# A graph-attention step in another order on every engine: elu beside the low half of x, scale factors before the exponential of z

### What is the reference?

```python
h = jnp.einsum('bnd,ade->bane', feat_in, W)
th = jnp.tanh(h)
attn_src = jnp.einsum('bane,aeo->bano', th, w_src)
attn_dst = jnp.einsum('bane,aeo->bano', th, w_dst)
attn = attn_src + jnp.swapaxes(attn_dst, 2, 3)
attn = jnp.where(attn >= 0, attn, LEAKY_ALPHA * attn)
attn = jnp.where(mask, jnp.float32(-999.0), attn)
attn = jax.nn.softmax(attn, axis=-1)
feat_out = jnp.einsum('banm,bame->bane', attn, h) + b
feat_out = jax.nn.elu(feat_out)
gate = jax.nn.sigmoid(feat_in @ H_w.T + H_b)
return gate * feat_out + (1.0 - gate) * feat_in
...
x = _layernorm(x + _L0_gnn_ref(x, adj, ...), axis=-1)
```

### What was edited?

The order of the step's work is changed on TensorE, ScalarE and VectorE; the operations and their sizes stay. `sum_neighbours` is split into `start_half` and `sum_head`, and the reciprocal is taken out of `gat_divide` as `invert_sums`. On TensorE gate parts, the transpose of x and two broadcasts now stand between head 5 and the second half's start, the projection of ahead moves from heads 8 to 11 to one part after each of heads 7 to 11 (two after the last), and the second broadcast for the next graph moves behind head 11. On VectorE `weigh_half(b, 1)` comes first and elu comes behind compare 9 and the low half of x. On ScalarE the score rows and the exponentials of d (`exp_gd`) come before that of z. POOL's program is not edited; its `v` and `gv` stand before elu's difference in both.

```diff
@@ PE
                                                 s_parts[:, g.p, :], start=True, stop=True)
                     last.then_inc(bcast_ready.sem, 1)
 
-                def sum_neighbours(g, i):
-
-                    h = SUM_ORDER[i]
-                    if i == 0:
+                def start_half(g, half):
+
+                    if half == 0:
+                        pe.wait_ge(gvals_ready.sem, gvals_ready.at(g))
                         pe.wait_ge(vals_ready.sem, vals_ready.at(g))
-                        pe.wait_ge(gvals_ready.sem, gvals_ready.at(g))
                         pe.wait_ge(neg_adj_ready.sem, neg_adj_ready.at(g))
-                    if i % HALF == 0:
-                        pe.wait_ge(half_read.sem, half_read.at(g, i // HALF))
-                        heads = slice(i, i + HALF)
-                        for t in range(NT):
-                            for m in range(NT):
-                                for r in range(2):
-                                    nc.tensor.matmul(sums[:, t, :, 1, :], neg_adj[:, g.p, m, t * P:(t + 1) * P],
-                                                     vals[g.p][:, r, m, heads, EV:2 * EV],
-                                                     start=(m == 0 and r == 0), stop=False, skip_group_check=True)
+                    pe.wait_ge(half_read.sem, half_read.at(g, half))
+                    heads = slice(half * HALF, (half + 1) * HALF)
+                    for t in range(NT):
+                        for m in range(NT):
+                            for r in range(2):
+                                nc.tensor.matmul(sums[:, t, :, 1, :], neg_adj[:, g.p, m, t * P:(t + 1) * P],
+                                                 vals[g.p][:, r, m, heads, EV:2 * EV],
+                                                 start=(m == 0 and r == 0), stop=False, skip_group_check=True)
+
+                def sum_head(g, h):
                     wait_weights(pe, g, h)
                     for t in range(NT):
                         for m in range(NT):
@@ -785,36 +785,68 @@
 
                 def gat_step(g):
                     n, ahead = g.next(), g.next().next()
-                    for i in range(HEADS):
-                        if i + 2 < HEADS:
-                            broadcast_scores(g, i + 2)
-                        elif exists(n):
-                            broadcast_scores(n, i + 2 - HEADS)
-                        sum_neighbours(g, i)
-                        if exists(n):
-                            if i == 0:
-                                transpose_th(n)
-                            elif i == 1:
-                                bias_values(n)
-                            elif i == 2:
-                                scores(n)
-                            elif i == 3:
-                                gate_part(n, 0, 0)
-                                gate_part(n, 0, 1)
-                            elif i == 4:
-                                relative_scores(n)
-                                gate_part(n, 0, 2)
-                            elif i == 5:
-                                gate_part(n, 1, 0)
-                                gate_part(n, 1, 1)
-                            elif i == 6:
-                                gate_part(n, 1, 2)
-                                if exists(ahead):
-                                    pe.wait_ge(gd_ready.sem, gd_ready.at(n))
-                                    transpose_x(ahead)
-                            elif i >= 8 and exists(ahead) and is_gat(ahead):
-                                for part in ((0,), (1, 2), (3, 4), (5,))[i - 8]:
-                                    values_part(ahead, part // KC, part % KC)
+                    prepare, project_ahead = exists(n), exists(ahead) and is_gat(ahead)
+                    broadcast_scores(g, 2)
+                    start_half(g, 0)
+                    broadcast_scores(g, 3)
+                    sum_head(g, 0)
+                    if prepare:
+                        transpose_th(n)
+                    broadcast_scores(g, 4)
+                    sum_head(g, 1)
+                    broadcast_scores(g, 5)
+                    if prepare:
+                        bias_values(n)
+                    sum_head(g, 2)
+                    if prepare:
+                        scores(n)
+                        gate_part(n, 0, 0)
+                    broadcast_scores(g, 6)
+                    sum_head(g, 3)
+                    if prepare:
+                        gate_part(n, 0, 1)
+                    broadcast_scores(g, 7)
+                    sum_head(g, 4)
+                    if prepare:
+                        gate_part(n, 0, 2)
+                        relative_scores(n)
+                    sum_head(g, 5)
+                    if prepare:
+                        gate_part(n, 1, 0)
+                    broadcast_scores(g, 8)
+                    if prepare:
+                        gate_part(n, 1, 1)
+                    if exists(ahead):
+                        pe.wait_ge(gd_ready.sem, gd_ready.at(n))
+                        transpose_x(ahead)
+                    broadcast_scores(g, 9)
+                    if prepare:
+                        gate_part(n, 1, 2)
+                    start_half(g, 1)
+                    broadcast_scores(g, 10)
+                    sum_head(g, 6)
+                    broadcast_scores(g, 11)
+                    sum_head(g, 7)
+                    if project_ahead:
+                        values_part(ahead, 0, 0)
+                    sum_head(g, 8)
+                    if project_ahead:
+                        values_part(ahead, 0, 1)
+                    sum_head(g, 9)
+                    if project_ahead:
+                        values_part(ahead, 0, 2)
+                    if prepare:
+                        broadcast_scores(n, 0)
+                    sum_head(g, 10)
+                    if project_ahead:
+                        values_part(ahead, 1, 0)
+                    sum_head(g, 11)
+                    if project_ahead:
+                        values_part(ahead, 1, 1)
+                    if prepare:
+                        broadcast_scores(n, 1)
+                    if project_ahead:
+                        values_part(ahead, 1, 2)
 
...
@@ ACT
                         load_mask(n)
                         keep_thT(n)
                         keep_h(n)
-                    if OFFLOADED:
-                        differences(g, OFFLOADED[0])
+                        keep_sd_hi(n)
+                    gate_scale(g)
+                    if exists(n):
+                        exp_gd(n)
                     if is_gat(b):
                         exp_z(b)
-                    gate_scale(g)
-                    if prepares_next(g):
-                        for which in (WV, WF) if g.layer + 1 == ATT else (W, H):
-                            split_weights_hi(act, g.layer + 1, which)
+                    if exists(ahead):
+                        split_hi(ahead)
                     if exists(n):
-                        keep_sd_hi(n)
+                        negate_adj(n)
+                        gate_tanh(n)
                     if exists(b) and is_att(b):
                         normalise_apply(b)
                     elif is_gat(b) and is_gat(older):
                         normalise_apply(older)
                     if exists(n):
-                        exp_gd(n)
-                        negate_adj(n)
                         keep_vals_hi(n)
-                    if exists(ahead):
-                        split_hi(ahead)
-                    if exists(n):
-                        gate_tanh(n)
-                    if OFFLOADED:
-                        differences(g, OFFLOADED[1])
-                    if exists(n):
                         keep_gvals_hi(n)
-                        add_one(g)
+                    if prepares_next(g):
+                        for which in (WV, WF) if g.layer + 1 == ATT else (W, H):
+                            split_weights_hi(act, g.layer + 1, which)
                     if exists(ahead) and is_gat(ahead):
                         tanh_h(ahead)
+                    if exists(n):
+                        add_one(g)
 
                 def keep_q(g):
 
...
@@ DVE
                     nc.vector.tensor_tensor(weighed[:, :, heads, :], weighed[:, :, heads, :], sums[:, :, :, 1, :],
                                             ALU.subtract).then_inc(half_read.sem, 1)
 
-                def gat_divide(g):
+                def invert_sums(g):
                     r = rden[:, :, :].rearrange("p t (h o) -> p t h o", o=1)
                     dve.wait_ge(half_read.sem, half_read.at(g))
                     nc.vector.reciprocal(r, weighed[:, :, :, E:EV]).then_inc(rden_ready.sem, 1)
+
+                def gat_divide(g):
+                    r = rden[:, :, :].rearrange("p t (h o) -> p t h o", o=1)
                     dve.wait_ge(rden_ready.sem, rden_ready.at(g))
```

(31 more changed lines are left out.)

### What did one profiled run look like?

One profiled execution on the slowest core, in us unless ns is written; L12 is line 12 of the kernel. 1 busy time (PEld: TensorE's weight loads), 2 busy tenths in 40 slices (PEclk: granted clock), 3 DMA queues, 4 the chain that ended last, 5 costly groups with the idle time before them and its releaser, 6 DMA issues. The chain is left out here.

```text
span 2910.7 us, 72166 instructions
## 1 busy us (share of the span) xinstructions
PE 2485.6 (85%) x26720; PEld 1876.5 (64%) x26816; DVE 2054.1 (71%) x3693; ACT 1415.0 (49%) x2571; POOL 1458.6 (50%) x1329
## 2 busy tenths in 40 slices
PE   6788888886999999999997788888888888888885
PEld 4566666665677777777775566666666666666664
DVE  4777777777566666666665777777777777777776
ACT  3445454544444455455454445454545454545543
POOL 2565656565322233323232565656666666666565
PEclk9999999999999999999999999999999999999998
DMA  1221121211111111111111212121212121212121
GB/s 54 80 63 60 61 65 57 66 55 62 53 43 45 51 50 51 51 51 51 40 48 52 69 59 64 57 68 53 68 56 66 60 64 58 63 58 63 58 63 46
DMA packets 149888, 167.74 MB, mean 58 GB/s; under 512 B 45222, under 2 KB 149808, under 8 KB 149808
## 3 DMA queue, kind: packets, MB, share of 16 engines
q1 hardware_dynamic: 114992, 158.25, 17.1%
q10 hardware_dynamic: 34816, 8.40, 1.3%
HBM read 115.09 MB, written 50.33 MB: 57 GB/s over the span
## 5 line engine op out<-in xcount | busy, mean ns | idle before, releaser
L1322 DVE SCALAR_TENSOR_TENSOR buf_a<-ps_b,mask 128x512 f16<-128x512 f32 x1152 | 772.2, 686 | 131.8 <-PE ps_b L756 118.0
L780 PE MATMUL ps_o<-buf_b,buf_a 128*128 128x66 f16 x9216 | 467.3, 193 | 0.3 <-DVE buf_a L1322 0.3
L260 PE MATMUL ps_h<-w_hi,x_hi 128*128 128x384 f16 x1152 | 378.6, 329 | 100.5 <-DVE x_lo L1295 98.6
L756 PE MATMUL ps_b<-s_parts,pick 128*128 128x256 f16 x2304 | 443.1, 274 | 20.5 <-DVE buf_a L1322 20.2
L780 PEld LDWEIGHTS ps_o<-buf_b,buf_a 128*128 128x128 f16 x9216 | 432.8, 98 | 22.9 <-DVE buf_a L1322 0.4
L262 PE MATMUL ps_h<-w_hi,x_lo 128*128 128x384 f16 x1152 | 378.1, 328 | 0.0
L261 PE MATMUL ps_h<-w_lo,x_hi 128*128 128x384 f16 x1152 | 377.9, 328 | 0.0
L1618 POOL TENSOR_TENSOR buf_b<-buf_g,buf_b 128x792 f16<-128x792 f32 x96 | 231.8, 2414 | 219.8 <-ACT buf_b L1072 219.8
L773 PE MATMUL ps_o<-buf_b,neg_adj 128*128 128x198 f16 x1536 | 172.5, 255 | 192.7 <-DVE buf_e L1339 192.7
L1295 DVE TENSOR_TENSOR x_lo<-ps_t,x_hi 128x768 f16<-128x768 f32 x128 | 122.5, 957 | 294.2 <-ACT x_hi L1028 294.2
L756 PEld LDWEIGHTS ps_b<-s_parts,pick 128*128 128x128 f16 x2304 | 202.7, 98 | 166.8 <-DVE buf_a L1322 70.9
(11 more groups left out here) (125 smaller groups left out, 6176.3 us busy)
## 6 DMA issues: line engine op xcount, KB each, us to landing
x_kept<-x_out SPq DMA_DIRECT2D x96, 384.0 KB, 2.5
x_in<-x_kept SPq DMA_DIRECT2D x96, 384.0 KB, 3.4
x_res<-x_kept SPq DMA_DIRECT2D x96, 384.0 KB, 3.2
x_in<-in_x SPq DMA_DIRECT2D x32, 384.0 KB, 3.4
x_res<-in_x SPq DMA_DIRECT2D x32, 384.0 KB, 3.1
out_x<-x_out SPq DMA_DIRECT2D x32, 384.0 KB, 2.5
mask<-in_adjT ACTq DMA_DIRECT2D x96, 64.0 KB, 1.9
pick<-s_parts SPq DMA_DIRECT2D x192, 6.0 KB
```

Of the source, the lines that this page charges most:

```text
L260: nc.tensor.matmul(dst, x_part, w_hi[:, w, k, :], start=(k == 0), stop=False)
L756: last = nc.tensor.matmul(ps_b[:, h % 2, m * N:(m + 1) * N], pick[:, g.p, h, m * P:(m + 1) * P], s_parts[:, g.p, :], start=True, stop=True)
L780: last = nc.tensor.matmul(sums[:, t, h % HALF].rearrange("p r e -> p (r e)"), w_att[:, h % NW, m, t * P:(t + 1) * P], vals[g.p][:, r, m, h ...
L1322: nc.vector.scalar_tensor_tensor(w_att[:, h % NW], ps_b[:, h % 2, :].rearrange("p (m n) -> p m n", m=NT), 0.0, mask[:, g.p], op0=ALU.is_lt ...
```

### How fast was the old version?

| what | before |
|---|---|
| time, median of 3 | 2910.5 us (2910.12 to 2910.84) |
| profiled execution: its time, its span | 2912.5 us, 2910.7 us |
| TensorE busy, share of the span | 2485.6 us, 85% |
| VectorE | 2054.1 us, 71% |
| ScalarE | 1415.0 us, 49% |
| POOL | 1458.6 us, 50% |
| mean granted TensorE clock | 0.985 of full |

### What was expected?

The prediction took TensorE to bound the steady graph-attention step; of 3.3 us of waits a step about 70%, 2.3 us, would go, 95 x 2.3 = 219 us saved, giving 2690 us, range 2615 to 2790.

### Did it help?

Change in run time: -11.4%.

The kernel takes 2580.45 us after the change (median of 4 runs, 2577.8 to 2582.11) against 2910.67 us before in the same comparison: ratio 0.8863, 95% interval 0.8848 to 0.8878, 330 us less.

The account below looks back on a forecast made before the run.

Parts of the forecast that it names:

- three waits on VectorE: TensorE's idle time in 400 us: 39.8 us for VectorE's scaling, 19.1 for the low half of x, 5.6 for score rows.
- the discount: Only about 70% of the 3.3 us a step expected, 2.3 us, as VectorE, 90% busy, lags TensorE somewhere.
- the ceiling: All three TensorE waits going entirely in 95 steps would save 314 us, giving 2596 us.
- the floor: TensorE's busy time in a steady graph-attention step, 17.2 us of 20.5 us.
- a tail: Behind compare 9: low half of x 0.96 us, elu 0.95, POOL's difference 1.81, low half of gv 2.44; 6.2 in all.
- its slack: At the step's end, 7.9 us of TensorE work behind broadcast 9 leaves the tail about a microsecond to spare.
- the work between head 5 and the second half: On TensorE, 3.5 us of gate products, a transpose and broadcasts, so the first half can be scaled meanwhile.
- The danger named: Late elu holds up POOL, gv's low half comes 4 us late, 0.7 us lost a step: 2975 us; slower 0.10.

### Why was the prediction wrong?

Right was what bounds the step and why time would fall. TensorE set the pace, and it stood idle for three waits on VectorE: the scaling of half of the sums, twice a step, the low half of x, and the score rows. The change put TensorE work into these waits; the listed ones fell from 64.5 to 5.7 us in 400 us, a steady step went from 20.68 to 17.05 us, and the kernel from 2910.7 to 2580.5 us. The main cause is the work now standing between head 5 and the start of the second half: with that work moved behind this start in the changed kernel, and nothing else undone, it took 2880.6 us (an estimated 60 of these 300 us lost are a lower granted clock, since a step without it was 2.5 us longer, 241 us over 95 steps); with the last gate part and the transpose of x alone put there in the kernel before, it took 2714.1 us, 194 us less than before.

Two steps of the sum failed, and both made the gain too small: 2.3 us a step were forecast, a steady step lost 3.6.

First, the discount. The prediction took 70% of the waits' 3.3 us a step, since VectorE, 90% busy, would lag TensorE somewhere. VectorE is busy for 96% of a steady stretch, and it lags TensorE by 0.25 us a step. A high busy share is no wait by itself: what counts is whether each result is ready where TensorE's order asks for it, and VectorE's and ScalarE's new orders were fitted to that. It could have gone otherwise: TensorE's new order over the old two took 2965.2 us, the new two under TensorE's old order 2928.6 us, both slower than before. In the changed kernel, compare 9, of 0.68 us, put back behind the low half of x, for which VectorE waits, cost 53 us; compare 5 put back behind 2.2 us of VectorE's own work cost 93 us; and ScalarE's old order cost 201 us, though ScalarE idles 45% of the span. These losses add up to more than the gain, so each alone spoils what the others bring.

Second, the ceiling. The prediction called 314 us, the listed idle time over 95 steps, what would be saved if all waits went entirely. 330 us were saved with a wait still left. Rows of TensorE in the kernel before:

```profile
2101.87 0.32 PE L260 MATMUL ps_h<-w_hi,x_hi 128*128 128x384 f16 x1
2102.04 0.33 PE L261 MATMUL ps_h<-w_lo,x_hi 128*128 128x384 f16 x1
...
2104.64 0.38 PE L756 MATMUL ps_b<-s_parts,pick 128*128 128x256 f16 x2
2104.86 0.40 PE L780 MATMUL ps_o<-buf_b,buf_a 128*128 128x66 f16 x8
...
2106.07 0.38 PE L756 MATMUL ps_b<-s_parts,pick 128*128 128x256 f16 x2
2107.49 0.89 PE L773 MATMUL ps_o<-buf_b,neg_adj 128*128 128x198 f16 x8 [1.03 <-DVE buf_e L1339]
```

The profile counts a matmul as busy until its modelled end: one of 384 columns shows 0.33 us, while the next starts 0.16 us after it. So a wait shows about 0.16 us less idle time than the gap in starts, and the rest passes as busy: a broadcast (L756) is followed after 0.22 us where nothing is waited for and after 1.42 us at the scaling, so that this wait lasted 1.20 us and is listed with 1.03. Before the change there were four waits a step, after it one, which gives about 0.5 us a step beyond the listed idle time. That is most of the 54.2 us, 0.57 us a step, by which TensorE's busy time for the same 26720 recorded matmuls fell. It fell by another 12.9 us where the last listed wait was closed too: with elu early again and the broadcast for head 8 one gate part later, the kernel took 2542.8 us. The prediction took 17.2 us of busy time a step for the floor; the changed kernel ran a whole step, waits included, in 17.05 us. The Trainium skill says in "Perfetto Trace Analysis", section "Identifying the Most-Contended Engine", that the matmul busy share is no good measure of the distance to the limit, and to use the matmuls' share of the peak rate and the busy share of the weight loads instead. The first is not worked out here; on the second this case agrees: the weight loads' busy time stayed (1876.5 and 1880.0 us), while their share of the span rose from 64% to 73%.

The prediction also followed a tail: behind compare 9 come the low half of x, elu, POOL's difference and the low half of gv, 6.2 us in all, and the next step's first sums wait for the last, with about a microsecond to spare. The tail was sized well, its slack was not. It took 6.1 us (1904.88 to 1910.99), but TensorE's work behind broadcast 9 is 6.8 us (1904.05 to about 1910.9), not the 7.9 us estimated, so that the low half of gv is ready only about when TensorE gets there. The sums started 0.25 us behind it, at 1911.24, since the scaling that they need too ended later still, at 1911.19. Likewise the work between head 5 and the second half was 2.7 us and not 3.5, and still enough. The danger named, that a late elu holds up POOL and makes the kernel slower, did not come true; POOL does idle 1.10 us for elu in every step, but its low half of gv still ends 0.20 us ahead of the scaling. Nor are the late places of elu and of the exponential of z, which this change is named after, a source of the gain: with both back at their early places the kernel took 2577.7 us.

### What carries over to other kernels?

Put the work of the bounding engine that depends on nothing between a result and its consumer, first at the wait that ends last; here one such move of 1.3 us of matmuls brought 194 us. Fit the other engines' orders to it: an operation that waits for a third engine, or takes long, must not stand ahead of one that the bounding engine wants next, however idle its engine is. Size a wait of TensorE by the starts of the matmuls on its two sides, not by the idle time listed.

### What did the hardware show that was not expected?

The granted clock can fall behind a short idle stretch. With the second half started directly behind head 5 (2880.6 us), TensorE idled 1.57 us a step, and behind it matmuls of 384 columns started 0.32 us apart instead of 0.16, at a granted clock of 0.50 (1.2 GHz), for about 3.6 us (2341.78 to 2345.36). It did so in some steps and not in others, with the same idle time ahead: 21.2 against 19.59 us. In 400 us of the kernel before, with idle stretches of up to 1.1 us in every step, the clock stayed at 1.00. So it did with TensorE's new order alone (2965.2 us), where TensorE idled 1.37, 1.68 and 1.25 us in a step. The length of the idle stretch alone thus does not tell whether the clock falls; what does stays open here.

VectorE and POOL hold each other up. In the kernel after, VectorE's low half of v, both of whose inputs are in SBUF, takes 1.44 us where it took 0.98 us before:

```profile
2112.27 0.98 DVE L1328 TENSOR_TENSOR buf_b<-h_sb,buf_b 128x792 f16<-128x792 f32 x1
```

In the kernel after it starts at 1908.07, while POOL's difference runs until 1908.66, and ends 0.85 us behind that. VectorE's division of the sums takes 1.38 us instead of 0.96 in the same way. In the kernel before it was POOL that paid: its low half of gv started 0.03 us behind VectorE's low half of v and took 2.44 us; with elu and the exponential of z back at their early places, where the two hardly overlap, they take 0.99 and 1.69 us:

```profile
2114.05 0.99 DVE L1358 TENSOR_TENSOR buf_b<-h_sb,buf_b 128x792 f16<-128x792 f32 x1 [0.63 <-ACT buf_b L1101]
...
2114.84 1.69 POOL L1655 TENSOR_TENSOR buf_b<-buf_g,buf_b 128x792 f16<-128x792 f32 x1 [1.70 <-ACT buf_b L1106]
```

The Trainium skill states in "SBUF — State Buffer", section "Who interferes with whom", that a VectorE instruction with two SBUF inputs contends with a POOL instruction that reads SBUF, and that the order of issue decides which of the two is blocked. The rows above agree: in each pair the one that started later took longer than it does alone. Some of VectorE's 96% was thus time spent blocked: its busy time is 2119.2 us in the kernel after and 2045.5 us in the version of 2542.8 us, for the same 3693 instructions.
